# Normalised rows left for the next stage, and an unrolled feature attention, in a fused eight-block network

**Trace summary.** One profiled execution on the slowest core, in us unless ns is written; L12 is line 12 of the kernel. 1 busy time (PEld: TensorE's weight loads), 2 busy tenths in 40 slices (PEclk: granted clock), 3 DMA queues, 4 the chain that ended last, 5 costly groups with the idle time before them and its releaser, 6 DMA issues. The chain is left out here.

```text
span 1617.3 us, 20802 instructions
## 1 busy us (share of the span) xinstructions
PE 1384.7 (86%) x7632; PEld 970.3 (60%) x7632; DVE 1073.8 (66%) x2187; ACT 623.9 (39%) x1159; POOL 346.3 (21%) x301
## 2 busy tenths in 40 slices
PE   3889999588999678899966899999779889889897
PEld 2545554267888567788852334333258667677676
DVE  5656555387678448767738566667266568898775
ACT  1354444353333224333321555556642334333321
POOL 3311100162433102243331340400040201020010
PEclk9799999789999898999986999999989989999899
DMA  6715320220000000000004413210000000000000
GB/s 144 97 29 73 52 30 2 81 71 1 1 1 1 1 1 1 1 1 1 0 34 49 89 32 58 30 21 2 1 1 1 1 0 1 1 0 1 14 13 26
DMA packets 32173, 39.03 MB, mean 24 GB/s; under 512 B 5986, under 2 KB 27210, under 8 KB 31946
## 3 DMA queue, kind: packets, MB, share of 16 engines
q1 hardware_dynamic: 32074, 37.73, 13.1%
HBM read 14.45 MB, written 2.10 MB: 10 GB/s over the span
## 5 line engine op out<-in xcount | busy, mean ns | idle before, releaser
L1302 DVE TENSOR_REDUCE attn_negm<-ps 128x2 f32<-128x1024 f32 (+3 forms) x256 | 255.9, 1021 | 88.6 <-PE ps L916 46.2
L1127 ACT ACTIVATE attn_probs<-ps 128x512 f32<-128x512 f32 (+3 forms) x512 | 237.1, 515 | 177.6 <-PE ps L944 100.0
L480 POOL TENSOR_TENSOR moe_h_low<-moe_h,moe_h_high 128x512 fp32r<-128x512 f32 x96 | 137.0, 1430 | 316.5 <-ACT moe_h_high L430 316.5
L936 PE MATMUL ps<-attn_qs,attn_ks 99*128 99x512 bf16 (+4 forms) x512 | 153.6, 347 | 30.7 <-ACT attn_probs L1127 18.9
L916 PE MATMUL ps<-attn_ks,attn_qs 96*128 96x512 bf16 (+4 forms) x512 | 142.4, 362 | 31.0 <-DMA attn_ks<-attn_part 20.9
L447 ACT ACTIVATE moe_silu<-ps 128x512 f32<-128x512 f32 x96 | 57.5, 599 | 235.1 <-PE ps L353 234.9
L1685 PE MATMUL ps<-sb_f_down,tail_h 128*128 128x256 f32 x512 | 123.2, 386 | 7.1 <-DVEq L1978 7.1
L936 PEld LDWEIGHTS ps<-attn_qs,attn_ks 102*128 102x128 bf16 (+1 forms) x512 | 49.1, 97 | 126.9 <-ACT attn_probs L1127 100.5
L957 PE MATMUL ps<-attn_probs,attn_va 128*32 128x512 f32 (+3 forms) x1024 | 118.3, 535 | 0.0
L1685 PEld LDWEIGHTS ps<-sb_f_down,tail_h 128*128 128x128 f32 x512 | 98.2, 193 | 24.2 <-DVEq L1978 7.3
L1951 DVE TENSOR_TENSOR tail_h<-tail_silu,ps 128x512 f32<-128x512 f32 x64 | 43.6, 682 | 89.5 <-PE ps L1675 57.3
(11 more groups left out here) (324 smaller groups left out, 3302.4 us busy)
## 6 DMA issues: line engine op xcount, KB each, us to landing
attn_qs<-attn_part SPq DMA_DIRECT2D x96, 128.0 KB, 4.4
attn_ks<-attn_part SPq DMA_DIRECT2D x48, 128.0 KB, 6.2
out_x<-x SPq DMA_DIRECT2D x4, 512.0 KB, 2.7
x<-in_x SPq DMA_DIRECT2D x1, 1536.0 KB, 9.7
attn_ks<-attn_part SPq DMA_DIRECT2D x24, 64.0 KB, 4.6
moe_raw<-in_f_gate SPq DMA_DIRECT2D x2, 512.0 KB, 6.8
moe_raw<-in_f_up SPq DMA_DIRECT2D x2, 512.0 KB, 8.0
moe_raw<-in_f_down SPq DMA_DIRECT2D x2, 512.0 KB, 8.6
```

The source lines that it names most:

```text
L480: pool.tensor_tensor(hc.low[:, j % RING, :], h[:, j % RING, :], hc.high[:, j % RING, :], ALU.subtract).then_inc(low_done, 1)
L936: last = pe.matmul(ps[:, SC + k, 0:width2(kt)], ks[0:ROWS2, b % 2, hd % KH, kt * P:(kt + 1) * P], qs[0:ROWS2, b % 2, hd, T - width2(kt):T] ...
L1127: act.activation(pr[:, s2 % RING, j, 0:n], ps[:, SC + k, 0:n], ACT.Exp, scale=HD ** -0.5).then_inc(exp_done, 1)
L1302: dve.tensor_reduce(m, ps[:, 2 * half:2 * half + 2, 0:width1(qt)], AX, ALU.max, negate=True).then_inc(r1_free, 1)
```

**Timings so far.**

| | before |
|---|---|
| median of 3 runs | 1620.43 us (1616.7 to 1627.98) |
| profiled execution | 1619.1 us, span 1617.3 us |
| TensorE matmul busy | 1384.7 us (86%) |
| VectorE busy | 1073.8 us (66%) |
| ScalarE busy | 623.9 us (39%) |
| GpSimd busy | 346.3 us (21%) |
| mean granted TensorE clock | 0.938 of full speed |

**Computes.**

```python
x = x + attention_causal(_layernorm(x), ...)      # 16 heads, linear bias
x = x + expert_ffn(_layernorm(x), ...)            # gated MLP plus product-key experts
n = _layernorm(x)                                 # the feature attention:
energy = jnp.einsum('bci,bcj->bij', n, n)
x = x + jnp.einsum('bcj,bij->bci', n, jax.nn.softmax(energy, axis=-1))
x = x + expert_ffn(_layernorm(x), ...)            # the same weights again
x = x + attention_rotary(_layernorm(x), ...)
x = x + sparse_ffn(_layernorm(x), ...)            # 2:4 sparsified hidden values
x = x + complex_scan(_layernorm(x), ...)
x = x + sparse_ffn(_layernorm(x), ...)
```

**Change tried.** One SBUF tensor of two batches' normalised rows now lives through the whole program. Each stage, near its end, computes the statistics of the batches that the next stage takes first, and writes their rows into it (two batches ahead of the expert feed-forwards and the feature attention, one ahead of the second attention and the last stage). The next stage starts with its transposes. The feature attention is unrolled in the batch order 0, 2, 1, 3, with buffers for all batches, a second bank for the energies, and later rows normalised by GpSimd. In the expert feed-forward the weight cuts of ScalarE all come after the first rows; in the last stage the low parts of the weights move from GpSimd to VectorE. Of the feature attention only the new lines are shown.

```diff
-        nb = [NormBuffers(Scope(nc, f"{name}_norm{i}", stack), 2 * NT) for i in range(2)]
+        nb, nb_next = (NormBuffers(Scope(nc, f"{name}_norm{i}", stack), tiles * NT) for i, tiles in enumerate((2, len(following))))
...
-        if parts:
-            place_raw(range(N_WTS, len(parts)))
-        xn = s.sb("xn", [P, 2, NT, D])
+        for k in range(N_WTS, len(parts)):
+            raw[k] = xn[:, k - N_WTS, :, :].rearrange("p t d -> p (t d)").rearrange("p (c f) -> p c f", c=parts[k][1].high.shape[1])
...
-        CUTS_BEFORE_ROWS, CUTS_BEFORE_CHUNKS = 3, 6
+        CUTS_BEFORE_ROWS, CUTS_BEFORE_CHUNKS = 0, 6
...
+            def leave(part):
+                if part == 0:
+                    dve.wait_ge(x_done, max(following) + 1)
+                    dve.wait_ge(transposed, B)
+                    ce = Chain(dve, next_steps, NormBuffers.steps(len(following) * NT))
+                    ce.start(0)
+                    tile_stats(dve, ce, x, [NT * f + t for f in following for t in range(NT)], nb_next)
+                elif part <= len(following):
+                    norm_apply(dve, x, following[part - 1], nb_next, xn[:, part - 1, :, :], NT * (part - 1))
+            dve.sem_inc(xn_ready, 2)
...
+            for k in range(2):
+                take(k)
             cn = Chain(dve, norm_steps, NormBuffers.steps(2 * NT))
-            for i in range(2):
-                cn.start(i)
-                tile_stats(dve, cn, x, [NT * ROWS[2 * i + k] + t for k in range(2) for t in range(NT)], nb[i])
-                if i == 0:
-                    for k in range(2):
-                        norm_apply(dve, x, ROWS[k], nb[0], xn[:, k, :, :], NT * k).then_inc(xn_ready, 1)
-                    for k in range(2):
-                        take(k)
-                else:
-                    dve.tensor_scalar(minus[:, :], nb[1].mv[:, :, 0], -1.0, None, ALU.mult).then_inc(stats_ready, 1)
+            cn.start(0)
+            tile_stats(dve, cn, x, [NT * ROWS[k] + t for k in (2, 3) for t in range(NT)], nb)
+            dve.tensor_scalar(minus[:, :], nb.mv[:, :, 0], -1.0, None, ALU.mult).then_inc(stats_ready, 1)
...
+                    if b == B - 1 and 5 <= j < 8:
+                        leave(j - 5)
...
+            def leave(part):
+                if part == 0:
+                    dve.wait_ge(free["dve"], jobs.count[("out", max(following), 1)])
+                    dve.wait_ge(ready, jobs.number[("rows", B - 1, DC - 1)])
+                    ce = Chain(dve, next_steps, NormBuffers.steps(len(following) * NT))
+                    ce.start(0)
+                    tile_stats(dve, ce, x, [NT * f + t for f in following for t in range(NT)], nb_next)
+                elif part <= len(following):
+                    norm_apply(dve, x, following[part - 1], nb_next, g["xn"][:, part - 1], NT * (part - 1))
             if causal:
                 dve.wait_ge(x0_in, 16)
-            c0 = Chain(dve, norm0_steps, NormBuffers.steps(NT))
-            c0.start(0)
-            norm_stats(dve, c0, g, 0, nb0)
-            c0.end()
-            norm_apply(dve, x, 0, nb0, xn).then_inc(xn_ready, 1)
+                c0 = Chain(dve, norm0_steps, NormBuffers.steps(NT))
+                c0.start(0)
+                norm_stats(dve, c0, g, 0, nb0)
+                c0.end()
+                norm_apply(dve, x, 0, nb0, xn).then_inc(xn_ready, 1)
+            else:
+                dve.sem_inc(xn_ready, 1)
...
+                if STEPS < t <= STEPS + 3:
+                    leave(t - STEPS - 1)
...
+    ORDER = [0, 2, 1, 3]
+    E_BANK, T_BANK, A_BANK = [0, 1], 2, 4
+    O_BANKS = [(5, 6), (7, 0)]
     with ExitStack() as stack:
         s = Scope(nc, name, stack, g["to_clear"])
+        nb, nb_next = NormBuffers(s, 2 * NT), NormBuffers(Scope(nc, name + "_next", stack), len(following) * NT)
+        minus = s.sb("minus", [P, 2 * NT])
+        later = s.sb("xn", [P, 2, NT, D])
+        xn = [g["xn"][:, 0], g["xn"][:, 1], later[:, 0], later[:, 1]]
+        xT = s.sb("xT", [P, B, DC, T])
+        negm = s.sb("negm", [P, B, DC])
+        pr = s.sb("probs", [P, B, DC, D])
+        den, rden = s.sb("den", [P, B, DC]), s.sb("rden", [P, B, DC])
+        attT = s.sb("attT", [P, B, DC, D])
...
         block = stack.enter_context(nc.Block())
         @block.tensor
         def _(pe):
+            def energy(k):
+                bank = E_BANK[k % 2]
+                if k >= 2:
+                    pe.wait_ge(exp_done, DC * (k - 1))
+                    pe.wait_ge(xn_ready, k - 1)
                 for i in range(DC):
                     for t in range(NT):
+                        last = pe.matmul(ps[:, bank, i * D:(i + 1) * D], xn[k][:, t, i * P:(i + 1) * P], xn[k][:, t, :],
                                          start=t == 0, stop=t == NT - 1)
                 last.then_inc(e_ready, 1)
+            def turn(k):
+                at_least(pe, xt_ready, k)
+                transpose_row(pe, ps, T_BANK, xn[k], ident).then_inc(tr_ready, 1)
+            def attention_turn(k):
+                pe.wait_ge(att_ready, k + 1)
+                at_least(pe, attt_ready, k)
                 for j in range(DC):
                     for i in range(DC):
+                        last = pe.transpose(ps[:, A_BANK, j * D + i * P:j * D + (i + 1) * P], pr[:, k, i, j * P:(j + 1) * P],
                                             ident[:, :])
                 last.then_inc(at_ready, 1)
+            def result(k):
+                pe.wait_ge(xt_ready, k + 1)
+                pe.wait_ge(attt_ready, k + 1)
+                at_least(pe, x_done, 2 * (k - 1))
+                if k == 1:
+                    pe.wait_ge(exp_done, DC * 3)
+                for m in range(2):
+                    for i in range(2):
+                        t = 2 * m + i
+                        for j in range(DC):
+                            last = pe.matmul(ps[:, O_BANKS[k % 2][m], i * D:(i + 1) * D], xT[:, k, j, t * P:(t + 1) * P],
+                                             attT[:, k, j, :], start=j == 0, stop=j == DC - 1)
+                    last.then_inc(out_ready, 1)
             energy(0)
+            turn(0)
+            energy(1)
+            turn(1)
+            attention_turn(0)
+            for k in range(2, B):
+                energy(k)
+                turn(k)
+                result(k - 2)
+                attention_turn(k - 1)
+            result(B - 2)
+            attention_turn(B - 1)
             result(B - 1)
         @block.scalar
         def _(act):
+            def exps(k):
+                act.wait_ge(max_ready, k + 1)
                 for i in range(DC):
+                    act.activation(pr[:, k, i, :], ps[:, E_BANK[k % 2], i * D:(i + 1) * D], ACT.Exp, bias=negm[:, k, i:i + 1],
+                                   accum_out=den[:, k, i:i + 1]).then_inc(exp_done, 1)
+            def copy_rows(k):
+                act.wait_ge(tr_ready, k + 1)
+                act.activation(xT[:, k, :, :], ps[:, T_BANK:T_BANK + DC, :], ACT.Copy).then_inc(xt_ready, 1)
+            def copy_attention(k):
+                act.wait_ge(at_ready, k + 1)
+                act.activation(attT[:, k, :, :], ps[:, A_BANK, :].rearrange("p (j i) -> p j i", j=DC), ACT.Copy).then_inc(attt_ready, 1)
+            exps(0)
+            copy_rows(0)
+            for k in range(1, B):
+                exps(k)
+                copy_rows(k)
+                copy_attention(k - 1)
             copy_attention(B - 1)
+        @block.gpsimd
+        def _(pool):
+            pool.wait_ge(stats_ready, 1)
+            for k in (2, 3):
+                for t in range(NT):
+                    c = NT * (k - 2) + t
+                    last = pool.tensor_scalar(xn[k][:, t, :], x[:, NT * ORDER[k] + t, :], minus[:, c:c + 1], nb.y[:, c:c + 1],
+                                              ALU.add, ALU.mult)
+                last.then_inc(xn_ready, 1)
         @block.vector
         def _(dve):
             cs = Chain(dve, soft_steps, 1)
+            def maxima(k):
+                dve.wait_ge(e_ready, k + 1)
+                dve.tensor_reduce(negm[:, k, :], ps[:, E_BANK[k % 2], :].rearrange("p (i j) -> p i j", i=DC), AX, ALU.max,
                                   negate=True).then_inc(max_ready, 1)
+            def divide(k):
+                dve.wait_ge(exp_done, DC * (k + 1))
+                cs.start(k)
+                cs.step(dve.reciprocal(rden[:, k, :], den[:, k, :]))
                 for i in range(DC):
+                    last = dve.tensor_scalar(pr[:, k, i, :], pr[:, k, i, :], rden[:, k, i:i + 1], None, ALU.mult)
                 last.then_inc(att_ready, 1)
+            def add_to_x(k):
+                for m in range(2):
+                    dve.wait_ge(out_ready, 2 * k + m + 1)
+                    xb = x[:, NT * ORDER[k] + 2 * m:NT * ORDER[k] + 2 * m + 2, :]
+                    dve.tensor_tensor(xb, xb, ps[:, O_BANKS[k % 2][m], :].rearrange("p (t d) -> p t d", t=2),
+                                      ALU.add).then_inc(x_done, 1)
```

(142 more changed lines are left out.)

**Estimate beforehand.** VectorE's normalisation was taken to hold up TensorE at stage borders, and a serial round the feature stage. Terms 7 + 18 + 7.4 + 6.4 + 6.3 = 45 us took 1620 to 1575 us, range 1565 to 1589.

**Effect.** New time over old: 0.9699, so faster.

The changed kernel takes 1575.29 us (median of 4 runs, 1570.41 to 1578.56) against 1624.2 us for the kernel before on the same chip (median of 4, 1616.7 to 1629.08): a ratio of 0.9699, 95% interval 0.9664 to 0.9734. The profiled execution took 1575.52 us, with a span of 1573.7 us.

What follows compares the result with a forecast made beforehand.

Steps and rivals of the forecast that it cites:

- What bounds the borders: At four stage borders TensorE waits 12.74, 8.97, 11.10 and 6.99 us while VectorE normalises the next stage's first rows.
- The feature stage: Feature attention, a serial round of 59 us; unrolled, 36 us of TensorE work plus some 5 us tail, 18 us less.
- The second feed-forward: Border ahead of the second feed-forward: with the rows in place the transposes start at once, 7.4 us less.
- two pushed-back products: In the feed-forwards added VectorE work may delay two products, 1 us each; a better-held clock pays about that back.
- The first feed-forward: Rows could come 11 us sooner, but ScalarE copies the queries only after six weight cuts; 7 us counted.
- The second attention: Border ahead of the second attention: two memsets stay, and about 6.4 of the 11.1 us go.
- The last stage: Rows are there 5.9 us earlier and the first weight remainders no longer wait for them: 6.3 us less.
- The added work on VectorE: About 8.6 us in each earlier stage for two batches; hidden in attention's 12.86 us idle stretch, may delay feed-forward products.
- The rival forecast: Left rows' arithmetic, some 40 us, lands on the path, weight loads keep half the gain: 1638 us; slower-by-over-1% chance 0.01.

**Why the prediction came out right, and which of its terms did not.**

The forecast was 1575 us, within 1565 to 1589; measured were 1575.29 us. The main cause of the gain is that TensorE no longer stands still for normalised rows: in the feature stage, where the batches no longer run as a serial round, that gives 20.7 us, and at the four other stage borders 26.9 in all; the profiles are 43.6 us apart, since the first attention took 4.0 us longer in the second one, which is not the change's doing. That the total agrees to 0.3 us is luck: the forecast took 45 us off 1620, and the medians measured side by side are 1624.2 and 1575.29, 48.9 apart. The terms agree less closely, so they are taken one by one. Lengths are those between the last additions to x of neighbouring stages.

**What bounds the borders.** It said that VectorE's normalisation ends TensorE's pause at the start of each stage and that rows left by the stage before remove it. That holds. With the left rows alone, and the feature stage back in its loop, the kernel took 1597.14 us instead of 1624.45 (ratio 0.9838, interval 0.9804 to 0.9871).

**The feature stage, forecast 18 us less (59 to 41).** Measured 20.7 less, 59.4 to 38.6 us, and this is the largest single source of the gain. The cause is the serial round: each energy product but the first waited for rows that VectorE wrote only after the maxima of the batch before, the next batch's statistics and a division. Writing the loops out without more buffers or another order left the stage at 59.1 us and the kernel at a ratio of 1.0 (0.9978 to 1.0022); the unrolled stage without left rows, that is buffers for all batches, a second bank for the energies, the new order and GpSimd for the later rows, took it to 46.2 us and the kernel to 1608.49 us. How much each of these four gives was not measured. At the second energy product the buffer was free at 558.25 and was written from 563.09, as VectorE was still busy with the statistics, so there the order of work held it back and not the buffer. In the changed kernel TensorE runs the last batches 8.2 us apart without a gap. The Trainium skill, Perfetto Trace Analysis, Optimization Strategy, reads "the same gap repeating for a stretch of the kernel on the engine that should be saturated" as a possible lack of buffers. The trace of the kernel before agrees in the repeated gap, with a pause of TensorE ahead of every one of the four energy products, 7.52, 6.35, 1.60 and 1.59 us; that buffers are what was lacking no run here shows by itself. The term was 2.7 us too small. It put TensorE's work at 9 us a batch, 36 in all, with 5 us beside it; TensorE was busy for 33.8 us (the pieces overlap at their ends, 8.2 us a batch) and idle for 4.8. So the 5 us were sized well and the work 2.2 us too large; the other 0.4 is the stage before, 59.4 us and not 59. All of it ran at the full clock (1.00 granted, 0.88 before).

**The second feed-forward, forecast 7.4 us less.** Measured 9.2. The 7.4 counted only the pause, and that much went: the transposes began 7.72 us after the last addition before and 0.37 after. Most of the remainder is the clock. Behind a pause of 8.97 us the 16 transposes took 3.67 us (0.50 granted), behind 2.68 us they take 1.97 (1.00), which is 1.7 us; 1.3 of it reaches the first gate product, which came 17.1 us after the addition before and comes 8.5 after. The last 0.6 was not traced. With left rows but the feature stage in its loop the pause was 5.22 us, the transposes took 3.68 us again, the first query products ran at the lower clock too, and this feed-forward took 214.6 us instead of 211.8. Of the clock the prediction had said only that it would pay back two pushed-back products; it paid more, and this is a step that was sized wrong. The Trainium skill, TensorE: Matmul & The Clock Gate, "What's actually happening", knows two states, 1.2 and 2.4 GHz; the trace agrees: 512-column products of one kind start 0.43 us apart at a granted clock of 0.50 and 0.23 us apart at 1.00.

**The first feed-forward, forecast 7 us less.** Measured 6.7. The reason given was the query copy behind six weight cuts, the last of them waiting for its load; the copy ran at 328.16, right behind that cut at 327.20, and TensorE waited 7.07 us for it. With the copy moved ahead of the last three cuts the wait was 1.05 us and the stage 4.3 us shorter, so the order of ScalarE's work did hold back about 4 us more of the gain: against the kernel before this stage is then 11.0 us shorter, as much as the forecast says the rows come sooner. The landing of that load, estimated near 323 us, was sized well: the cut that waited for it began at 327.20 in a run in which this stage started 4.0 us later.

**The second attention, forecast 6.4 us less.** Measured 4.1 between the two profiles, but this stage varies: without left rows it took 348.2, 351.6 and 351.3 us, with them 344.1, 346.6 and 344.3. The means differ by 5.4 us. Its first split of rows starts 5.3 us sooner after the border. The one microsecond to the forecast is missing because the new block's first instruction on VectorE came 3.2 us after the last addition, not 2.1: the third load issue in the small block between took 1.50 us, not 0.42. That is not the change's doing, as kernels without left rows show 1.4 and 1.6 us for it too, and others with left rows 0.4. The next 1.2 us are in part the clock: behind this border the full clock came back after nine query products, and after seven before.

**The last stage, forecast 6.3 us less.** Measured 6.9. The first gate product came 11.05 us after the last addition before, waiting for a weight remainder of GpSimd, and comes 5.01 after, waiting for VectorE's split of the rows. The weight remainders that GpSimd did in 2.35 us each take VectorE 1.22 us. How much of the gain is the left rows and how much this move was not measured apart. The Trainium skill, GPSIMD Engine Reference, Elementwise — side-by-side cycle accounting, has a two-input addition of twice this length at a ratio of 1.96; here it is 1.93.

**The added work on VectorE, forecast hidden.** Nearly all of it is. In the first attention it fills 288.13 to 296.74, inside what had been idle, and VectorE still waits 3.83 us before its next task. In the first feed-forward two batches' rows cost no more than one batch's: 228.8 us in the changed kernel, which leaves two there, and 228.9 in the one with the feature loop kept, which leaves one. All of VectorE is busy for 1074.9 us, 1073.8 before: the work has moved, not grown. The rival forecast, 40 us of it on the path and 1638 us, did not come about. The work shows only at the end of the feature stage, where it stands ahead of the last additions: there it costs 1.6 us in the changed kernel (the stage closes 2.3 us behind TensorE's last product, and 0.7 without left rows), and about 3.6 us where the stage kept its loop.

**What the sum left out.** The terms come to 45 us; the profiles show 47.6 us over the last five stages, less 4.0 us by which the first attention took longer. Nothing in that stage's start was changed but a buffer's place. The first split of its rows began at 21.49 us in the changed kernel, and at 18.37 and 17.76 in two other kernels with the same code for it, so the 4.0 us vary from run to run and are not the change's. The trace shows where 3.7 of them lie: ScalarE's third weight cut stands ahead of the first copy of rows and waited for the load of x, which took 13.4 us to land and 9.7 in the kernel before. Why the load took longer is open.

**The two halves are worth more together.** Measured alone, the unrolled stage gives 16.0 us (1624.45 - 1608.49) and the left rows 27.3 us (1624.45 - 1597.14), 43.3 in sum; together about 49 by the ratio. On whole times that difference is within the intervals. The stage lengths of the profiles show it; for the feature stage and the second feed-forward they agree within 1.1 us between kernels with the same code there: in the feature stage 13.1 and 3.4 alone, 20.7 together, and in the second feed-forward 0.2 and 6.4 alone, 9.2 together. The unrolled stage hides most of the work of leaving rows (1.6 us show, 3.6 in the loop), and behind its end, with a pause of 2.68 us and not 5.22, TensorE kept the full clock.

**What to carry to other kernels.**

Look at what ends the first wait of every stage: if it is a small computation on data that the stage before finished long ago, move it under that stage's matmuls, but not ahead of the instruction that closes the stage, where the same work cost 1.6 and 3.6 us here. Count a pause of TensorE with the slower matmuls behind it, 1.7 us here for the first 16. And before a loop is blamed for waits named issue, write it out alone: here it gave nothing, while the unrolled stage with more buffers, a new order and GpSimd's help gave 13 us.

**What the runs showed of the hardware that was not expected.**

How unlike two borders are whose pauses differ by little: behind 2.68 us of idleness the 16 transposes ran at the full clock (1.97 us), behind 5.22 us the same 16 ran at half of it (3.68 us), and the first query products after them too (0.63 us each, not 0.39). The length of the pause alone doesn't tell it: behind 8.97 us the transposes ran at half clock too, but the query products after them at full clock (0.39), and with the query copy moved earlier the clock fell to half 1.5 us after the query products had begun, with no pause longer than 2.27 us just before. Also, the time from the last addition of a stage to the next stage's first VectorE instruction was 0.3 to 0.4 us at most borders, but 2.1 to 3.3 us at the second attention, where a small block that only issues three loads stands between; the longer times go with a third issue of 1.4 to 1.6 us instead of 0.4.
